# A graph-attention layer on one core: a smaller first piece of x, a later identity, and caps, results and a small fill moved

## The chip, the core and the metric

The kernel runs on one core of a Trainium2 chip. The metric is the device time of one execution in microseconds; the time before is the median of three runs.

## The reference

A graph-attention layer over N = 4096 nodes with 128 features, an ELU, a residual and a layernorm over the features (eps 1e-5):

```
h = inp @ W
s1 = h @ a1;  s2 = h @ a2
e = jax.nn.leaky_relu(s1[:, None] + s2[None, :], negative_slope=ALPHA)
att = jnp.where(adj > 0, e, NEG_INF)
att = jax.nn.softmax(att, axis=1)
h_prime = att @ h
return jax.nn.elu(h_prime)
...
x = _layernorm(x + _L0_gnn_ref(x, adj, L0_gnn_W, L0_gnn_a), axis=-1)
```

x is 4096 x 128 in fp32, adj is 4096 x 4096 in int32 (64 MB) with one entry in 256 set, ALPHA is 0.2.

## The kernel before

**The computation.** exp of the leaky sum is written as a maximum of two products, so that no exponential of a 4096 x 4096 matrix is needed. Up to factors that cancel in the softmax, the weight of neighbour j for row i is max(r_i, q_j) times a factor f_j, where r comes from s1 and q and f from s2. The factor f_j goes into y_j = f_j * h_j with f_j itself as a 129th column, so one matmul gives the weighted sum and its denominator. A mask tile holds a huge number (OPEN times the entry) where adj is 1 and 0 elsewhere, and p = min(max(r, q), mask) is one DVE instruction (`weigh`, line 748; `weigh_piece`, line 753, for part of the columns). r is capped at CUT so that it stays below the mask.

**Tiles and order.** The rows i are worked off in 4 chunks of 1024 (8 tiles of 128), and in each chunk the neighbours j in 32 steps of 128. A step is one p tile of 128 x 1024, and TensorE runs 8 matmuls for it (`add_up`, line 1106), one for each row tile, p as the stationary operand and y (129 columns) as the moving one; each fp32 matmul shows as two records in the trace. Sums stay in PSUM over the chunk. Two steps are a unit: 1 MB of adj comes in one transfer into `adj_ring` (4 units), ACT turns it into masks (`mask`, line 547), DVE makes two p tiles into `p_ring` (8 steps), TensorE uses them up and counts `p_used`.

**The beginning.** SP issues the weights, x_next, the further pieces of x and, between and behind them, adj; ACT issues x_head (columns 0 to 511 of the transposed x) and the identity. TensorE warms up, multiplies W by a (line 1043), and makes the h tiles (line 1051) as the pieces of x land. The scores s1 and s2 are copied by DVE (lines 700, 702); s1 of chunk 0 is split in three bf16 parts (DVE, lines 709 to 715), turned by a matmul with a bf16 copy of the identity (line 1066, the copy `ident_short` by ACT, line 515) and spread over all partitions by matmuls with `choose` (line 1074), and ACT copies it out (line 498). A maximum over the first two chunks' s2 (`early_top`) sets the scale of the first 16 steps of chunk 0; r for them is `early_r` (ACT, line 525, in two halves of 640 and 384 columns), and q is `early_q`. The first two masks (steps 0 and 1) are made by DVE (line 732), those of steps 2 and 3 by ACT (line 564), all later ones by ACT's `mask`. The first four steps go in pieces of 640 and 384 columns. The masks cap the first two steps at CUT themselves, so `early_r` is capped only ahead of step 2: in the loop over `k in range(PAIR, HALVED)` each half is capped (line 772) just before its first use there. ACT multiplies y by f tile by tile (line 537: 0, 1, 2, 3, then groups of four); GpSimd does the groups from tile 12 on (`spread_y`, line 390), the first of them as soon as ACT has counted `y_scaled`. ACT's order is `copy_h(0)` (lines 507, 509) behind `ident_short` and `sum_of_x(0)` (line 492).

**The chunks.** At the end of a chunk DVE takes the sums out (`totals`), and in the next chunk GpSimd, ACT and DVE do ELU, residual, layernorm and store beside the stream; the steps at which these come are set by constants (TOTALS_AT and so on) and by the position in `turn_of_steps`.

**The end.** The last chunk's last 12 steps are run tile by tile in six groups, `TAIL`: three tiles, then one at a time, so that the last stages of one group run beside the matmuls of the next. For a group, DVE takes floor and scale of the sums (lines 971 to 974), ACT opens h (line 661) and makes exp (line 666), DVE adds x and makes the moments (lines 981 to 1005), GpSimd makes rstd and shift (lines 465 to 470), and ACT writes the result (line 675) one group later; SP stores it (line 371). The last group's result is written by DVE (line 856). The matmuls of groups 3 and 4 wait until exp of groups 1 and 2 has read the bank that they share. Ahead of group 5 comes one matmul with a tiny `fill` (line 1173), which gives a row without neighbours the mean of h; `fill` is the sum of h in bf16 parts, made by DVE (lines 952 to 961) ahead of `last_totals(0)`.

Of the kernel before, what the change touches and what calls it, by code (L numbers as in the profile page):

```python
# [30 lines left out]
ALU = mybir.AluOpType  # L31
# [19 lines left out]
GROUPS = len(TAIL)  # L51
LATE = 4
# [5 lines left out]
FILL = 2.0 ** -115  # L58
WARM = 2 * P
# [24 lines left out]
PIECES = ((0, HALF), (HALF, ROWS), (ROWS, 2 * ROWS), (2 * ROWS, 3 * ROWS), (3 * ROWS, 3 * ROWS + HALF), (3 * ROWS + HALF, 4 * ROWS))  # L84
# [5 lines left out]
def gat_layer(nc, x_rows, x_head, x_next, x_c1, x_c2, x_c3, x_last, packed, identity, adj, out, r_dram):  # L90
    with ExitStack() as ctx:
# [384 lines left out]
        def _(act):  # L476
            act.dma_start(xT[:, 0:HALF], x_head).then_inc(xT_landed[0], 16)
            act.dma_start(ident[:], identity).then_inc(ident_landed, 16)
# [33 lines left out]
            act.wait_ge(w_landed, 16)  # L512
            nc.scalar.copy(choose[:], choice.unsqueeze(2).broadcast_to([LINES, TILES, P])).then_inc(choose_set, 1)
            act.wait_ge(ident_landed, 16)
            nc.scalar.copy(ident_short[:], ident[:]).then_inc(ident_short_set, 1)
            sum_of_x(0)
# [137 lines left out]
            for g in range(GROUPS):  # L654
# [14 lines left out]
                if g >= 1:  # L669
                    act.wait_ge(shift_ready, g)  # L670
                    if g == 1:
                        act.wait_ge(stored[c % 2], 16)
                    for n in TAIL[g - 1]:
# [7 lines left out]
        def _(dve):  # L681
# [72 lines left out]

            dve.wait_ge(early_qf_ready, 1)
            dve.wait_ge(first_mask, 1)
            dve.wait_ge(r_raw, 1)
            weigh_piece(0, HALVES[0]).then_inc(piece_ready, 1)
            dve.wait_ge(r_raw, 2)
            weigh_piece(0, HALVES[1]).then_inc(p_ready, 1)  # L760
            dve.wait_ge(first_mask, 2)
            weigh_piece(1, HALVES[0]).then_inc(piece_ready, 1)
            weigh_piece(1, HALVES[1]).then_inc(p_ready, 1)
            for k in range(PAIR, HALVED):
# [4 lines left out]
                for half, cols in enumerate(HALVES):  # L769
                    if k == PAIR:  # L770
                        dve.wait_ge(p_ready, PAIR)
                        nc.vector.tensor_scalar(early_r[:, cols], early_r[:, cols], CUT, None, ALU.min).then_inc(r_ready, 1)
                        dve.wait_ge(r_ready, half + 1)
                    weigh_piece(k, cols).then_inc(p_ready if half else piece_ready, 1)
# [117 lines left out]

            for c in range(1, CHUNKS):
# [36 lines left out]
                turn_of_steps(2, last_stages)  # L930
                if c < CHUNKS - 1:
                    turn_of_steps(TURNS - 1, None)
# [16 lines left out]

            high, low = fill[:, 0:P], fill[2 * PART:3 * PART, 0:P]  # L950
            dve.wait_ge(fill_set, 1)
            nc.vector.memset(fill_weights[0:3 * PART], FILL).then_inc(fill_ready, 1)
# [253 lines left out]
```

## Time and profile before

| | us |
|---|---|
| median of 3 runs | 251.34 |
| lowest, highest | 251.25, 252.07 |
| profiled execution, its own time | 251.40 |
| its span | 249.6 |
| TensorE busy (matmul) | 242.8, 97% of the span |
| DVE busy | 219.1, 88% |
| ACT busy | 150.6, 60% |
| GpSimd busy | 54.2, 22% |

The span runs from the first to the last instruction of the core; 1.8 us of the execution lie around it. All times below are from the start of the span. Matmuls overlap their weight loads, so a busy TensorE says only that one was in flight; how fast it goes is read from the starts.

### The profile page before, as it was taken

What the parts mean: (1) busy time and instruction counts of PE and PEld (TensorE: products, weight loads), DVE (VectorE), ACT (ScalarE), POOL (GpSimd) and SP (SyncE); (2) the same over time, 40 slices, a digit from 0 to 9 for tenths busy, and PEclk for the clock granted to TensorE, in tenths of its full rate; (3) what the DMA queues carried; (4) which work ended last, traced back from release to release, by engine and by line L of the source; (5) the groups of instructions that cost most, each with busy time, mean ns of one, the idle gap of its engine ahead of it and who ended that gap; (6) DMA issues with size and microseconds to landing.
All of it is one profiled execution on the core that took longest, in us unless ns stands there. A gap on an engine that the chain in (4) does not pass through costs nothing.

```text
span 249.6 us, 5510 instructions
## 1 busy us (share of the span) xinstructions
PE 242.8 (97%) x2148; PEld 240.3 (96%) x2148; DVE 219.1 (88%) x356; ACT 150.6 (60%) x142; POOL 54.2 (22%) x47
## 2 busy tenths in 40 slices
PE   7999999999999999999999999999999999999991
PEld 5999999999999999999999999999999999999991
DVE  1599899999999999997679999986769999999873
ACT  4789999986862197567444845574463853530361
POOL 0001026797005914000005004000004004100242
PEclk9999999999999999999999999999999999999999
DMA  7999999999999299999998797999887494200011
GB/s 229 359 429 415 425 410 384 399 398 416 424 428 427 121 311 427 404 425 431 396 311 319 244 354 263 328 404 379 310 332 273 142 412 189 84 3 0 0 55 34
DMA packets 13012, 75.47 MB, mean 302 GB/s; under 512 B 1456, under 2 KB 2496, under 8 KB 5056
## 3 DMA queue, kind: packets, MB, share of 16 engines
q1 hardware_dynamic: 11232, 69.61, 71.1%
q0 software_dynamic: 1472, 5.26, 6.0%
q10 hardware_dynamic: 288, 0.33, 0.4%
q8 instruction: 13, 0.21, 0.4%
q14 instruction: 7, 0.06, 0.1%
HBM read 73.08 MB, written 2.11 MB: 301 GB/s over the span
## 4 chain that ended last, share of the span: by engine, by line
PE 91%; DVE 3%; DMA 2%; issue 1%; POOL 1%; ACT 1%; DVEq 0%; POOLq 0%
PE ps L1106 86%; PE ps L1051 3%; DMA weights<-packed 2%; POOL rstd L466 1%; DVE resid L993 1%; DVE stats L1001 1%; DVE part_sum L987 1%; ACT res L675 0%; ACT exp_h L666 0%; DVE moments L1005 0%; DVE num L981 0%; PE ps L1074 0%; PE ps L1043 0%; POOL minus_mean L465 0%; POOL shift L470 0%
## 5 line engine op out<-in xcount | busy, mean ns | idle before, releaser
L1106 PE MATMUL ps<-y,p_ring 128*128 128x129 f32 (+1 forms) x1984 | 223.7, 275 | 0.0
L1106 PEld LDWEIGHTS ps<-y,p_ring 128*128 128x128 f32 x1984 | 222.5, 192 | 0.4
L748 DVE SCALAR_TENSOR_TENSOR p_ring<-r,q,mask_ring 128x1024 f32<-128x1024 f32 x108 | 141.8, 1358 | 13.5 <-PE ps L1106 13.3
L547 ACT ACTIVATE mask_ring<-adj_ring 128x2048 bf16<-128x2048 int32 x62 | 117.8, 1910 | 55.0 <-DVE p_ring L748 50.0
L435 POOL TENSOR_TENSOR h_new<-num,scale 128x1024 f32<-128x1024 f32 x3 | 14.4, 4796 | 82.5 <-issue 65.3
L748 DVE SCALAR_TENSOR_TENSOR p_ring<-early_r,early_q,mask_ring 128x1024 f32<-128x1024 f32 x12 | 16.4, 1409 | 0.0
L390 POOL TENSOR_TENSOR y<-y 128x512 f32<-128x512 f32 x5 | 7.8, 1579 | 31.1 <-ACT y L537 20.6
L560 ACT ACTIVATE exp_h<-h_new 128x1024 f32<-128x1024 f32 x3 | 3.2, 1058 | 16.9 <-POOL h_new L435 16.9
L446 POOL TENSOR_TENSOR rstd<-moments,power 128x8 f32<-128x8 f32 x3 | 7.8, 2595 | 22.9 <-issue 14.9
L661 ACT ACTIVATE open_h<-ps 128x128 f32<-128x128 f32 (+1 forms) x6 | 1.9, 310 | 15.3 <-DVE floored L971 14.2
L1051 PE MATMUL ps<-weights,xT 128*128 128x130 f32 x64 | 8.5, 281 | 0.0
L1051 PEld LDWEIGHTS ps<-weights,xT 128*128 128x128 f32 x64 | 7.6, 191 | 0.6 <-DVE weights L692 0.3
L1106 PE MATMUL ps<-y,xT 128*128 128x129 f32 x64 | 8.1, 275 | 0.0
L856 DVE TENSOR_SCALAR res<-resid,moments,rstd 128x128 f32<-128x128 f32 x25 | 6.8, 341 | 1.1 <-POOL rstd L466 1.1
L1106 PEld LDWEIGHTS ps<-y,xT 128*128 128x128 f32 x64 | 7.6, 192 | 0.0
L422 POOL TENSOR_SCALAR y<-y,drop 128x1032 f32<-128x1032 f32 x2 | 6.9, 3462 | 0.0
L465 POOL TENSOR_SCALAR minus_mean<-moments 128x1 f32<-128x1 f32 (+1 forms) x5 | 1.1, 227 | 24.1 <-DVE moments L1005 24.1
L753 DVE SCALAR_TENSOR_TENSOR p_ring<-early_r,early_q,mask_ring 128x640 f32<-128x640 f32 (+1 forms) x8 | 5.7, 747 | 0.4 <-ACT early_r L525 0.3
L845 DVE BATCH_NORM_STATS2 stats<-resid 128x6 f32<-128x128 f32 x24 | 4.9, 278 | 0.0
L748 DVE SCALAR_TENSOR_TENSOR xT<-r,q,mask_ring 128x1024 f32<-128x1024 f32 x4 | 4.9, 1276 | 0.0
L675 ACT ACTIVATE res<-resid,shift,rstd 128x128 f32<-128x128 f32 x7 | 3.2, 488 | 2.3 <-POOL shift L470 2.3
L827 DVE SCALAR_TENSOR_TENSOR num<-h_sum,empty,ps 128x128 f32<-128x128 f32 x16 | 4.4, 337 | 0.0
(130 smaller groups left out, 97.3 us busy)
## 6 DMA issues: line engine op xcount, KB each, us to landing
adj_ring<-adj SPq DMA_DIRECT2D x62, 1024.0 KB, 7.3
adj_ring<-adj SPq DMA_DIRECT2D x4, 512.0 KB, 8.8
x_sb<-x_rows POOLq DMA_DIRECT2D x4, 512.0 KB, 7.6
r<-r_dram POOLq DMA_DIRECT2D x3, 512.0 KB, 4.6
out<-res POOLq DMA_DIRECT2D x3, 512.0 KB, 7.9
xT<-x_c SPq DMA_DIRECT2D x2, 512.0 KB, 5.6
out<-res SPq DMA_DIRECT2D x5, 64.0 KB, 1.7
xT<-x_head ACTq DMA_DIRECT2D x1, 256.0 KB, 4.0
```

Source lines behind the costliest of these rows:

```text
L390: nc.gpsimd.tensor_tensor(y3[:, t, 0:P], y3[:, t, 0:P], f[:, t].unsqueeze(2).broadcast_to([P, Y_GROUP, P]), ALU.mult).then_inc(y_spread, 1)
L422: nc.gpsimd.tensor_scalar(y3[:, t, 0:YW], y3[:, t, 0:YW], drop[:], None, ALU.mult).then_inc(y_dropped, 1)
L435: nc.gpsimd.tensor_tensor(rows_of(h_new, tiles).rearrange("p (n c) -> p n c", c=P), rows_of(num, tiles).rearrange("p (n c) -> p n c", c=P) ...
L446: nc.gpsimd.tensor_tensor(rstd[:, t], moments[:, t, 1], power[:, t], ALU.pow).then_inc(rstd_ready, 1)
L547: nc.scalar.activation(mask_ring[:, s], adj_ring[:, s], ACT.Relu, scale=OPEN).then_inc(mask_ready, 1)
L748: nc.vector.scalar_tensor_tensor(p_tile, rows, q_col, m, ALU.max, ALU.min).then_inc(p_ready, 1)
L753: return nc.vector.scalar_tensor_tensor(p_ring[:, k, cols], early_r[:, cols], early_q[:, k:k + 1], m, ALU.max, ALU.min)
L827: u = nc.vector.scalar_tensor_tensor(num[:, n * P:(n + 1) * P], h_sum[:], empty[:, n:n + 1], a[:, n, 0:P], ALU.mult, ALU.add)
L845: u = nc.vector.bn_stats(stats[:, n, 0:6], resid[:, n * P:(n + 1) * P])
L856: u = nc.vector.tensor_scalar(res[:, c % 2, cols], resid[:, cols], moments[:, n, 0:1], rstd[:, n:n + 1], ALU.subtract, ALU.mult)
L1051: return nc.tensor.matmul(h_home(t), xT[:, t * P:(t + 1) * P], w_ext, start=True, stop=True)
L1106: m = nc.tensor.matmul(sums_of(c, k, n)[:, 0:YW], p_of(c, k)[:, n * P:(n + 1) * P], y_tile, start=(first and slot == 0), stop=True, skip_g ...
```

## The change

Six edits:

1. x's first piece on ACT's queue is two tiles (256 columns) instead of four; the next piece, on SP's queue, is six tiles. TensorE waits for the second piece ahead of tile 2.
2. ACT issues the identity's transfer only when the weights have landed, and `sum_of_x(0)` comes ahead of the bf16 copy of the identity.
3. The first half of `early_r` is capped right after the first piece of step 0, the second half behind the first piece of step 2 as before.
4. In the last chunk ACT writes the results of group 0 and of group 1 behind exp of group 2; those of groups 2, 3 and 4 stay behind exp of groups 3, 4 and 5.
5. DVE makes `fill` in chunk 1, behind the p tile of the fourth step of its fourth turn, instead of in the tail.
6. The last result waits for rstd alone; the waits for the moments and for the store that last used the buffer are dropped (rstd is made from the moments, and ACT waited for that store).

```diff
+RESULTS_BEHIND = ((), (), (0, 1), (2,), (3,), (4,))
+FILL_AT = 3
...
-PIECES = ((0, HALF), (HALF, ROWS), ...
+HEAD = 2 * P
+PIECES = ((0, HEAD), (HEAD, ROWS), ...
...
-            act.dma_start(xT[:, 0:HALF], x_head).then_inc(xT_landed[0], 16)
-            act.dma_start(ident[:], identity).then_inc(ident_landed, 16)
+            act.dma_start(xT[:, 0:HEAD], x_head).then_inc(xT_landed[0], 16)
             act.wait_ge(consts_set, 1)
...
             act.wait_ge(w_landed, 16)
+            act.dma_start(ident[:], identity).then_inc(ident_landed, 16)
             nc.scalar.copy(choose[:], choice.unsqueeze(2).broadcast_to([LINES, TILES, P])).then_inc(choose_set, 1)
+            sum_of_x(0)
             act.wait_ge(ident_landed, 16)
             nc.scalar.copy(ident_short[:], ident[:]).then_inc(ident_short_set, 1)
-            sum_of_x(0)
...
-                if g >= 1:
-                    act.wait_ge(shift_ready, g)
-                    if g == 1:
+                for done in RESULTS_BEHIND[g]:
+                    act.wait_ge(shift_ready, done + 1)
+                    if done == 0:
                         act.wait_ge(stored[c % 2], 16)
-                    for n in TAIL[g - 1]:
+                    for n in TAIL[done]:
...
+            def cap_rows(half):
+
+                if half == 0:
+                    dve.wait_ge(piece_ready, 1)
+                else:
+                    dve.wait_ge(p_ready, PAIR)
+                nc.vector.tensor_scalar(early_r[:, HALVES[half]], early_r[:, HALVES[half]], CUT, None, ALU.min).then_inc(r_ready, 1)
...
             weigh_piece(0, HALVES[0]).then_inc(piece_ready, 1)
+            cap_rows(0)
             dve.wait_ge(r_raw, 2)
             weigh_piece(0, HALVES[1]).then_inc(p_ready, 1)
             dve.wait_ge(first_mask, 2)
+            dve.wait_ge(r_ready, 1)
             weigh_piece(1, HALVES[0]).then_inc(piece_ready, 1)
...
-                    if k == PAIR:
-                        dve.wait_ge(p_ready, PAIR)
-                        nc.vector.tensor_scalar(early_r[:, cols], early_r[:, cols], CUT, None, ALU.min).then_inc(r_ready, 1)
-                        dve.wait_ge(r_ready, half + 1)
+                    if k == PAIR and half == 1:
+                        cap_rows(1)
+                        dve.wait_ge(r_ready, 2)
...
+            def split_mean():
+...
...
+                def spread_fill(k):
+                    if k == FILL_AT:
+                        split_mean()
+
                 if c < CHUNKS - 1:
-                    turn_of_steps(TURNS - 1, None)
+                    turn_of_steps(TURNS - 1, spread_fill if c == 1 else None)
...
-            dve.wait_ge(last_moments_ready, GROUPS)
             dve.wait_ge(last_rstd_ready, GROUPS)
-            dve.wait_ge(stored[c % 2], 16)
             normalise(c, TAIL[-1]).then_inc(final_res_ready, 1)
...
-                if t * P == HALF:
+                if t * P == HEAD:
                     pe.wait_ge(xT_landed[1], 16)
```

How the caps move, on DVE at the beginning of the stream (`early_r` is r, the rows of 640 columns are the first halves). Before:

```order
L732 TENSOR_SCALAR mask_ring<-adj_ring 128x1024
L753 SCALAR_TENSOR_TENSOR p_ring<-early_r,early_q,mask_ring 128x640
L753 SCALAR_TENSOR_TENSOR p_ring<-early_r,early_q,mask_ring 128x384
L753 SCALAR_TENSOR_TENSOR p_ring<-early_r,early_q,mask_ring 128x640
L753 SCALAR_TENSOR_TENSOR p_ring<-early_r,early_q,mask_ring 128x384
L772 TENSOR_SCALAR early_r<-early_r 128x640
L753 SCALAR_TENSOR_TENSOR p_ring<-early_r,early_q,mask_ring 128x640
L772 TENSOR_SCALAR early_r<-early_r 128x384
L753 SCALAR_TENSOR_TENSOR p_ring<-early_r,early_q,mask_ring 128x384
```

The same place after the change:

```order
L735 TENSOR_SCALAR mask_ring<-adj_ring 128x1024
L756 SCALAR_TENSOR_TENSOR p_ring<-early_r,early_q,mask_ring 128x640
L764 TENSOR_SCALAR early_r<-early_r 128x640
L756 SCALAR_TENSOR_TENSOR p_ring<-early_r,early_q,mask_ring 128x384
L756 SCALAR_TENSOR_TENSOR p_ring<-early_r,early_q,mask_ring 128x640
L756 SCALAR_TENSOR_TENSOR p_ring<-early_r,early_q,mask_ring 128x384
L756 SCALAR_TENSOR_TENSOR p_ring<-early_r,early_q,mask_ring 128x640
L764 TENSOR_SCALAR early_r<-early_r 128x384
L756 SCALAR_TENSOR_TENSOR p_ring<-early_r,early_q,mask_ring 128x384
```

The first cap has gone from ahead of step 2 to between the two pieces of step 0; the second is where it was.

How the results move, on ACT in the tail (`open_h` and `exp_h` once for each group, `res` the results). Before:

```order
L661 ACTIVATE open_h<-ps 128x384
L666 ACTIVATE exp_h<-ps,scale 128x128 x3
L661 ACTIVATE open_h<-ps 128x128
L666 ACTIVATE exp_h<-ps,scale 128x128
L675 ACTIVATE res<-resid,shift,rstd 128x128 x3
L661 ACTIVATE open_h<-ps 128x128
L666 ACTIVATE exp_h<-ps,scale 128x128
L675 ACTIVATE res<-resid,shift,rstd 128x128
```

After:

```order
L664 ACTIVATE open_h<-ps 128x384
L669 ACTIVATE exp_h<-ps,scale 128x128 x3
L664 ACTIVATE open_h<-ps 128x128
L669 ACTIVATE exp_h<-ps,scale 128x128
L664 ACTIVATE open_h<-ps 128x128
L669 ACTIVATE exp_h<-ps,scale 128x128
L678 ACTIVATE res<-resid,shift,rstd 128x128 x4
L664 ACTIVATE open_h<-ps 128x128
```

Group 0's three results, which stood ahead of `open_h` and `exp_h` of group 2, now stand behind them, together with group 1's one.

## Rows read from the trace of the kernel before

**Rows 1.** The chain that ended last, in order of time: start us, us, what
```profile
14.02 13.08 PE ps L1106 x112
...
60.04 170.64 PE ps L1106 x1528
...
236.77 0.03 issue
...
246.75 0.04 DVEq L1032
246.79 0.40 issue
```

**Rows 2.** Timeline of TensorE, three short windows: start us, us, engine, line, op, count
```profile
17.42 0.77 PE L1106 MATMUL ps<-y,p_ring 128*128 128x129 f32 x4
...
22.83 1.03 PE L1106 MATMUL ps<-y,p_ring 128*128 128x129 f32 x6
...
238.54 0.69 PE L1106 MATMUL ps<-y,p_ring 128*128 128x129 f32 x4
```

**Rows 3.** Timeline of all engines, 0 to 14 us, in brackets idle before and releaser
```profile
7.72 0.80 ACT L507 COPY y<-ps 128x768 f32<-128x768 f32 x1 [0.60 <-DVE scores L702]
...
9.43 0.61 PE L1074 MATMUL ps<-s_lines,choose 24*128 24x128 bf16 x8
...
12.22 0.69 DVE L732 TENSOR_SCALAR mask_ring<-adj_ring 128x1024 bf16<-128x1024 int32 x1 [0.29 <-DMA adj_ring<-adj]
...
12.97 0.88 DVE L753 SCALAR_TENSOR_TENSOR p_ring<-early_r,early_q,mask_ring 128x640 f32<-128x640 f32 x1
```

**Rows 4.** Timeline of DVE, 14 to 22 us
```profile
14.13 1.94 DVE L753 SCALAR_TENSOR_TENSOR p_ring<-early_r,early_q,mask_ring 128x384 f32<-128x384 f32 x3 [0.28 <-ACT early_r L525]
16.18 0.49 DVE L772 TENSOR_SCALAR early_r<-early_r 128x640 f32<-128x640 f32 x1
16.70 0.89 DVE L753 SCALAR_TENSOR_TENSOR p_ring<-early_r,early_q,mask_ring 128x640 f32<-128x640 f32 x1
...
19.77 1.28 DVE L748 SCALAR_TENSOR_TENSOR p_ring<-early_r,early_q,mask_ring 128x1024 f32<-128x1024 f32 x1
...
21.12 2.09 DVE L748 SCALAR_TENSOR_TENSOR p_ring<-early_r,early_q,mask_ring 128x1024 f32<-128x1024 f32 x1
```

**Rows 5.** Windows: stretch, length, busy by engine, PEclk, DMA share, GB/s
```profile
12.20:17.80 5.60, 5.60 (x50) 5.37 (x48) 5.11 (x8) 4.63 (x10) 0.00 (x0) 1.00 1.04 433
```

**Rows 6.** DMA issues, each in its own window: KB, us from issue to landing
```profile
weights<-packed SPq DMA_DIRECT2D x1, 134.0 KB, 3.8
...
ident<-identity ACTq DMA_DIRECT2D x1, 64.0 KB, 4.6
...
adj_ring<-adj SPq DMA_DIRECT2D x1, 1024.0 KB, 12.0
...
out<-res SPq DMA_DIRECT2D x1, 64.0 KB, 1.6
```

**Rows 7.** Timeline of ACT and GpSimd, 17 to 22 us
```profile
17.82 1.91 ACT L547 ACTIVATE mask_ring<-adj_ring 128x2048 bf16<-128x2048 int32 x1 [0.96 <-DMA adj_ring<-adj]
...
21.08 1.05 POOL L390 TENSOR_TENSOR y<-y 128x512 f32<-128x512 f32 x1 [20.63 <-ACT y L537]
```

**Rows 8.** Timeline of the tail, 236 to 245 us
```profile
236.79 1.26 ACT L675 ACTIVATE res<-resid,shift,rstd 128x128 f32<-128x128 f32 x3 [1.17 <-POOL shift L470]
...
238.12 0.35 ACT L666 ACTIVATE exp_h<-ps,scale 128x128 f32<-128x128 f32 x1
...
244.30 0.17 DVE L1014 RECIPROCAL scale<-ps 128x1 f32<-128x1 f32 x1 [0.52 <-PE ps L1106]
```

**Rows 9.** Timeline of DVE: chunk 1 at 114 us, and the fill's first and last instruction
```profile
114.11 2.65 DVE L748 SCALAR_TENSOR_TENSOR p_ring<-r,q,mask_ring 128x1024 f32<-128x1024 f32 x2 [0.93 <-PE ps L1106]
...
229.49 0.17 DVE L952 MEMSET fill_weights<- 96x128 bf16 x1
...
230.64 0.28 DVE L961 TENSOR_TENSOR fill<-fill_rest,fill_middle 32x128 bf16<-32x128 f32 x1
```

More of the change, by code:

```diff
@@ L83 @@
 EPS = 1e-5
-PIECES = ((0, HALF), (HALF, ROWS), (ROWS, 2 * ROWS), (2 * ROWS, 3 * ROWS), (3 * ROWS, 3 * ROWS + HALF), (3 * ROWS + HALF, 4 * ROWS))
+HEAD = 2 * P
+PIECES = ((0, HEAD), (HEAD, ROWS), (ROWS, 2 * ROWS), (2 * ROWS, 3 * ROWS), (3 * ROWS, 3 * ROWS + HALF), (3 * ROWS + HALF, 4 * ROWS))
 LEAD = 5
@@ L891, in _ @@
                     nc.vector.tensor_copy(h_sum[:], hsum_ps).then_inc(hsum_copied, 1)
+            def split_mean():
+                high, low = fill[:, 0:P], fill[2 * PART:3 * PART, 0:P]
+                dve.wait_ge(fill_set, 1)
+                nc.vector.memset(fill_weights[0:3 * PART], FILL).then_inc(fill_ready, 1)
+                nc.vector.memset(fill[0:PART, P:YW], float(N)).then_inc(fill_ready, 1)
+                nc.vector.tensor_copy(high, h_sum[:]).then_inc(fill_split, 1)
+                dve.wait_ge(fill_split, 1)
+                nc.vector.tensor_tensor(fill_rest[:], h_sum[:], high, ALU.subtract).then_inc(fill_split, 1)
+                dve.wait_ge(fill_split, 2)
+                nc.vector.tensor_copy(fill_middle[:], fill_rest[:]).then_inc(fill_split, 1)
+                dve.wait_ge(fill_split, 3)
+                nc.vector.tensor_copy(fill[PART:2 * PART, 0:P], fill_middle[PART:2 * PART]).then_inc(fill_ready, 1)
+                nc.vector.tensor_tensor(low, fill_rest[2 * PART:3 * PART], fill_middle[2 * PART:3 * PART], ALU.subtract
+                                        ).then_inc(fill_ready, 1)
             for c in range(1, CHUNKS):
@@ L948, in _ @@
             dve.wait_ge(lonely_ready, 1)
-            high, low = fill[:, 0:P], fill[2 * PART:3 * PART, 0:P]
-            dve.wait_ge(fill_set, 1)
-            nc.vector.memset(fill_weights[0:3 * PART], FILL).then_inc(fill_ready, 1)
-            nc.vector.memset(fill[0:PART, P:YW], float(N)).then_inc(fill_ready, 1)
-            nc.vector.tensor_copy(high, h_sum[:]).then_inc(fill_split, 1)
-            dve.wait_ge(fill_split, 1)
-            nc.vector.tensor_tensor(fill_rest[:], h_sum[:], high, ALU.subtract).then_inc(fill_split, 1)
-            dve.wait_ge(fill_split, 2)
-            nc.vector.tensor_copy(fill_middle[:], fill_rest[:]).then_inc(fill_split, 1)
-            dve.wait_ge(fill_split, 3)
-            nc.vector.tensor_copy(fill[PART:2 * PART, 0:P], fill_middle[PART:2 * PART]).then_inc(fill_ready, 1)
-            nc.vector.tensor_tensor(low, fill_rest[2 * PART:3 * PART], fill_middle[2 * PART:3 * PART], ALU.subtract
-                                    ).then_inc(fill_ready, 1)
             dve.wait_ge(x_landed[c % 2], 16 * (c // 2 + 1))
```

## The prediction

> **What bounds the kernel now.** I read the chain that ended last first. From 14.02 to the last matmul it is TensorE's stream of line 1106 almost alone, and its longest piece is 1528 records in 170.64 us [rows 1]: 0.1117 us each. An fp32 matmul leaves two records, a step of the stream (one 128-row block of neighbours, 8 tiles) sixteen, so a step lasts 1.787 us. DVE makes a step's p in 1.28 us, ACT the masks of two steps in 1.91. So time can only be won where the stream begins, where it halts, and after its last matmul. The clock is 1.00 in the stretch shown [rows 5] and full in every slice of the page.
>
> Halts: I looked for groups of matmuls that take longer than their count. Four records from 17.42 take 0.77 instead of 3 x 0.112 + 0.275 = 0.61, six from 22.83 take 1.03 instead of 0.83, and in the last pass four from 238.54 take 0.69 instead of 0.61 [rows 2]. The late record of the first is the stream's 33rd (14.00 + 33 x 0.112 is 17.7), the start of step 2; that of the second, at 23.26, starts step 5. The third is in the first matmul of group 4 (the tail's fifth of six). Together 0.16 + 0.20 + 0.08 = 0.44 us.
>
> Why they halt. Step 2: its first piece of p comes at 16.70 + 0.89 = 17.59, behind the cap at 16.18 [rows 4]. Step 5: its p starts at 21.12 and takes 2.09 instead of 1.28, because GpSimd's multiplication of y runs from 21.08 for 1.05 [rows 4, 7]; it ends at 23.21. Third: ACT makes exp of group 2 at 238.12 to 238.47, behind three results of group 0 (236.79, 1.26 us) [rows 8], and the matmuls of group 4 write into the bank that this exp reads.
>
> Now the beginning, where most of the diff is. The stream's first p starts at 12.97 behind the second mask on DVE's queue, and that mask (12.22, 0.69 us) had waited for adj's second half-unit (one step's 512 KB) to land [rows 3]. And p of step 4 starts at 19.77, when ACT's mask of unit 2 is done (17.82 + 1.91 = 19.73); ACT had waited 0.96 us for that unit to land [rows 4, 7], 12.0 us after its issue [rows 6]. The DMA engines are full from 12.2 to 17.8 (share 1.04, 433 GB/s) [rows 5]. So the beginning hangs on bytes of adj, not on x or the weights.
>
> **The change, part by part.** The sum is made against the profiled execution (251.40 us, span 249.6); it is 0.06 above the median of the runs, 251.34.
>
> *First piece of x, identity.* Ahead of the weights' landing the engines now carry 128 KB less of x and no identity. Half of x_head's 256 KB at 433 GB/s [rows 5] is 0.3 us, so the weights (3.8 us after their issue, at 4.5 [rows 6]) should come at about 4.2 instead of 4.5, and the h tiles, scores and maxima 0.3 us sooner. x_next grows by what x_head loses, so tiles 2 to 7 land no later than before. The bytes ahead of adj's units are the same in all, so adj's second half-unit lands at 12.2 and unit 2 at 17.8 as before; I allow 0.15 us either way for smaller packets. The second mask therefore still starts at 12.22, and what is won ahead of it becomes a longer wait: the stream begins at 14.0 as before, gain 0.
> The identity is issued on ACT's queue at about 4.25; the issue there pushes the cast of choose, which is needed only at 9.43 [rows 3]. How long it takes to land is not shown: at least 1.6 us (64 KB on idle engines at the end), at most the 4.6 us that it took before behind x_head [rows 6], so between 5.9 and 8.9. I take 7.3, since its 8 rows per engine now alternate with rows of x on full engines. ACT turns to it after the sum of x at about 7.0; the copy of h behind it has then 0.5 us to spare. At 8.9 it costs: 0.3 for the cast, 1.1 for the copy (0.80 of it for six tiles of eight [rows 3]), choose's matmuls at 10.3 instead of 9.43, the stream 0.85 later, and 0.85 - 0.36 = 0.5 at step 5, as the next part shows.
>
> *Caps of r.* The same two operations (0.49 and 0.35 us), earlier. The first fills the 0.28 us in which DVE waited for ACT [rows 4] and delays the pieces behind it by 0.2: the first piece of step 1 is ready at 15.7, TensorE asks for it at 15.86 (14.07 + 16 x 0.112). The first piece of step 2 is then ready at 17.1 and the halt of 0.16 goes. But DVE is then idle until 19.77, since p of step 4 still waits for its mask; p of step 5 still starts at 21.12 and still meets GpSimd's operation, which follows from the same mask by way of four ACT operations. It ends at 23.21, and step 5 begins at 23.26 as before. TensorE, which without a halt would be 0.16 + 0.20 = 0.36 us ahead there, loses that much in one place instead of two. **What the beginning and the caps win is given back there: net 0**, with 0.36 of gain and 0.5 of loss as ends.
>
> *Tiny fill.* Seven DVE instructions, 1.43 us (229.49 to 230.92) [rows 9], leave the tail and go into chunk 1, about 108 us. There DVE is up to 8 steps ahead and waits for TensorE to free a slot, at 114.11 for 0.93 us [rows 9]; with some 0.5 us of it a step it catches up within three steps, before the sums of the chunk. Cost 0. In the tail group 0 begins 0.2 us sooner, and nothing waits for it: DVE idles 0.52 us for the last matmuls in any case [rows 8]. Gain 0.
>
> *Results of groups 0 and 1 behind exp of group 2.* ACT makes exp of group 2 at about 237.0, so the third halt goes: **0.08 us**. The four results that move end by 239.1; group 3's exp (at 240.00 before) then waits at most 0.1, which DVE's 0.52 covers. The stores of groups 0 and 1 go 1 us later and have 6 us to spare.
>
> *Two waits dropped.* The final result waits for rstd; its semaphore comes at 246.75, the wait instruction on DVE ends at 246.79, and the result starts at 247.19: 0.40 us in which nothing is shown to run [rows 1]. With one condition left, the wait is carried by the result itself. Bounds: 0.40 if the gap belongs to the wait instruction; 0 if it belongs to the result. The chain's other handoff from GpSimd, to ACT at 236.77, takes 0.03 [rows 1]. I take **0.40**, as no other DVE operation here has such a gap in front of it; but ACT's, too, had the wait for the store in front of it, which speaks against.
> The Trainium skill (SBUF — State Buffer, "Who interferes with whom") lists tensor_scalar, which the result is, among the operations that can claim the port pair shared with GpSimd. If it is this claim, against GpSimd's rstd, that takes 0.40 us, the gap stays and the sum is 0.08; no row here shows which it is.
>
> Sum: 0 + 0 + 0.08 + 0.40 = 0.48. 251.40 - 0.48 = 250.9. A measurement of this kernel can tell about 0.3% (0.75 us) from no change, so this counts as no change.
>
> **The rivals.**
> *The gap stays.* The 0.40 us belongs to the result, not to the waits. Then the sum is 0.08: 251.3. For it: ACT's case above. Against: every other DVE operation of the last group starts 0.02 to 0.05 us after what it waits for.
> *p of step 5 comes first.* It starts 0.04 us after GpSimd's operation. If it came ahead, it would end at 22.4, TensorE would not halt at 23.26, and the 0.36 us would be kept: 250.6; if adj lands 0.15 sooner as well, 250.4. For it: 0.04 us is little. Against: both follow from the same mask by fixed steps, and the change moves neither. A DVE operation slowed by one of GpSimd's is what the rows show: 2.09 is 1.28 plus 0.8 of GpSimd's 1.05 [rows 4, 7]. The Trainium skill (SBUF — State Buffer, "SBUF: two separate sides") says that whichever of the two starts first has the shared pair for its whole instruction; by that the order of the two starts decides. The trace agrees as far as it goes, with GpSimd first and DVE 0.8 us longer.
> *The identity comes late: slower.* If each of its rows waits for many of x's, everything behind ACT's cast moves. A landing past 8.4 starts to cost at step 5, one past 8.9 makes the kernel slower than before, one past 9.6 (5.3 us after issue) by 0.75; at 9.8 the stream begins 1.8 us late, step 5 is 1.4 late: 251.4 + 1.4 - 0.5 = 252.3. Against: before, with x_head ahead of it on its own queue and x_next beside it, it landed 4.6 us after its issue [rows 6].
> *The change doesn't do what it says.* The weights land no sooner; since their time is not on the path to adj, the sum stays 250.9.
>
> **How the numbers follow.** Forecast 0.51; gap stays 0.22; p first or adj sooner 0.17; identity late 0.07 (most of it past the 0.75); other 0.03. The range goes from 250.4 (the second rival) to 251.6 (the gap stays, and 0.3 lost to a late identity or adj); past it lie most of the third rival and pieces of the second. The forecast's own range is 250.7 to 251.1. Faster by over 0.3% (under 250.6; not all of the second rival) and slower come from the same cases: faster 0.19, within 0.3% 0.75, slower 0.06.
>
> **What would show it.** Right: weights at 4.2; second mask still at 12.2 behind adj; no halt at 17.7; step 5 still at 23.26 with a longer halt in front of it, p of step 5 still 2.09; the split of the mean at 108 with no halt of TensorE; no halt at 238.5; the final result 0.04 after rstd. Wrong: a stream that reaches step 5 before 23.1; a cast of the identity that starts after 8; 0.4 us still in front of the final result.

## The result, and the profile after

The changed kernel takes 253.25 us (median of 9 runs, 252.83 to 255.72); the kernel before, run beside it, 251.59 (9 runs, 251.25 to 252.21). The ratio is 1.009, 95% interval 1.0071 to 1.011: slower by 1.66 us in the medians and by 2.3 in the means (253.96 against 251.65), where 250.9 with a range of 250.4 to 251.6 was forecast. The profiled execution is one of the longer ones, 254.52 us with a span of 252.7 and a mean granted clock of 0.992.

First the chain of waits (start us, us, what). Before, its first matmul of the stream stood at 14.02 [rows 1].

```profile
0.74 2.72 DMA weights<-packed
3.46 0.02 issue
3.48 7.35 DMA ident<-identity
10.83 0.02 issue
10.85 0.31 ACT ident_short L519
11.16 0.04 issue
11.20 0.23 PE ps L1082
...
12.22 0.60 PE ps L1090 x8
...
14.90 3.35 PE ps L1067 x22
18.24 12.51 PE ps L1122 x112
```

The end of the run now hangs on the identity: 64 KB, issued at 3.48, landed at 10.83. Before, it took 4.6 us [rows 6]. The stream begins at 18.08 (on the timeline), 4.1 us later than before, and choose's matmuls at 12.22 instead of 9.43 [rows 3].

The timeline shows who waited for it, and what the pieces behind it look like:

```profile
10.85 0.30 ACT L519 CAST ident_short<-ident 128x128 bf16<-128x128 f32 x1 [4.87 <-DMA ident<-identity]
11.05 0.79 ACT L509 COPY y<-ps 128x768 f32<-128x768 f32 x1
...
11.20 0.23 PE L1082 MATMUL ps<-ident_short,s_parts 128*24 128x128 bf16 x1 [1.85 <-ACT ident_short L519]
...
16.51 0.89 DVE L756 SCALAR_TENSOR_TENSOR p_ring<-early_r,early_q,mask_ring 128x640 f32<-128x640 f32 x1 [0.44 <-ACT early_q L534]
```

ACT sits idle 4.87 us, TensorE 1.85. The stream's first p follows ACT's `early_q` (16.19 + 0.29), at the end of the chain behind the identity. Before, it had two things to follow, 0.02 us apart: the second mask, which had waited for adj (12.22 + 0.69) [rows 3], and `early_q`, which hangs on x. The timeline of the kernel before has the latter too:

```profile
12.64 0.29 ACT L531 ACTIVATE early_q<-scores,early_q_bias 128x16 f32<-128x16 f32 x1
```

The windows of this run (stretch, length, busy by engine, granted clock, DMA share, GB/s) show a second loss:

```profile
9.20:11.20 2.00, 0.15 (x2) 0.00 (x1) 0.27 (x1) 0.35 (x2) 0.00 (x0) 1.00 0.99 360
...
11.20:12.70 1.50, 1.35 (x13) 1.06 (x13) 0.87 (x6) 0.99 (x3) 0.00 (x0) 1.00 1.05 421
12.70:14.50 1.80, 1.80 (x13) 1.75 (x11) 0.63 (x2) 1.80 (x3) 0.00 (x0) 0.64 1.04 424
14.50:16.40 1.90, 1.90 (x10) 1.90 (x10) 1.11 (x4) 1.07 (x4) 0.00 (x0) 0.50 1.05 442
16.40:18.05 1.65, 1.65 (x16) 1.65 (x15) 1.50 (x3) 1.62 (x6) 0.00 (x0) 0.94 1.02 432
18.05:24.00 5.95, 5.95 (x56) 5.95 (x55) 5.91 (x10) 5.95 (x10) 0.45 (x1) 1.00 0.69 260
```

TensorE did almost nothing from 9.2 to 11.2. Its granted clock was still 1.00 when it took up work again, then fell to a mean of 0.64 and to 0.50, the 1.2 GHz level: 10 matmul records in 1.9 us at 14.5, where the full clock makes 17 (the run with the busy TensorE below). It was back when the stream began. Before, the clock stood at 1.00 there [rows 5].

What is left of the 4.1 us: the span is 3.1 us longer. 0.5 us came back in the tail, as its timeline shows:

```profile
240.85 0.37 ACT L669 ACTIVATE exp_h<-ps,scale 128x128 f32<-128x128 f32 x1
241.12 1.63 ACT L678 ACTIVATE res<-resid,shift,rstd 128x128 f32<-128x128 f32 x4
...
241.30 1.06 PE L1122 MATMUL ps<-y,xT 128*128 128x129 f32 x8
...
250.34 0.35 DVE L868 TENSOR_SCALAR res<-resid,moments,rstd 128x128 f32<-128x128 f32 x1 [0.66 <-POOL rstd L469]
```

The four results stand behind exp of group 2, and group 4's eight records in x take 1.06 with no halt among them: the 0.08 us of before [rows 2] are gone. The last result starts 0.66 us after DVE's last work; in the kernel before it was 1.07. The halts at steps 2 and 5, 0.36 us together, don't occur either, since all masks are there long before so late a stream asks for them. 4.1 - 0.36 - 0.08 - 0.41 = 3.2, against the 3.1 of the span.

### The profile page after: what moved, and what is told of

Its sections match the earlier page's. It is cut to its first block, busy times and chain, and to the rows that moved or that the text cites. A ratio compares the mean times of both kernels' runs of the same rounds, so it can differ in the third digit from the quotient of the medians.

```text
span 252.7 us, 5509 instructions
## 1 busy us (share of the span) xinstructions
PE 244.8 (97%) x2148; PEld 242.6 (96%) x2148; DVE 217.9 (86%) x356; ACT 150.4 (60%) x142; POOL 56.2 (22%) x47
## 4 chain that ended last, share of the span: by engine, by line
PE 92%; DMA 4%; DVE 1%; issue 1%; POOL 1%; ACT 0%; POOLq 0%; DVEq 0%
PE ps L1122 89%; DMA ident<-identity 3%; PE ps L1067 2%; DMA weights<-packed 1%; POOL rstd L469 0%; PE ps L1090 0%; PE ps L1104 0%; DVE num L999 0%; DVE resid L1011 0%; DVE res L868 0%; ACT ident_short L519 0%; DVE stats L1019 0%; DVE part_sum L1005 0%; PE ps L1082 0%; POOL minus_mean L468 0%
## 5 line engine op out<-in xcount | busy, mean ns | idle before, releaser
L393 POOL TENSOR_TENSOR y<-y 128x512 f32<-128x512 f32 x5 | 9.7, 1948 | 34.4 <-ACT y L540 23.1
L664 ACT ACTIVATE open_h<-ps 128x128 f32<-128x128 f32 (+1 forms) x6 | 1.9, 313 | 16.8 <-DVE floored L989 15.2
L1067 PE MATMUL ps<-weights,xT 128*128 128x130 f32 x64 | 10.6, 325 | 0.0
L1067 PEld LDWEIGHTS ps<-weights,xT 128*128 128x128 f32 x64 | 9.7, 234 | 0.6 <-DVE weights L695 0.3
L1057 PE MATMUL ps<-warm 128*128 128x256 bf16 x15 | 3.4, 419 | 1.1 <-DVE warm L685 1.1
```

The costliest lines, as they stand in the source:

```text
L393: nc.gpsimd.tensor_tensor(y3[:, t, 0:P], y3[:, t, 0:P], f[:, t].unsqueeze(2).broadcast_to([P, Y_GROUP, P]), ALU.mult).then_inc(y_spread, 1)
L1067: return nc.tensor.matmul(h_home(t), xT[:, t * P:(t + 1) * P], w_ext, start=True, stop=True)
```

## The experiments

All medians are of runs beside the kernel before on the same chip. The experiments form three sets, and differences are taken within a set: the first four (kernel before 251.68 us); waits, caps and GpSimd held (251.64); the last four (251.61). My theory: the identity waits for the transfers issued ahead of it, also for those on the other queue, and its late landing is all of the loss. The rivals: another edit costs as well; the clock is what costs.

**Identity early.** The changed kernel, with the transfer where it was before.

```diff
+            act.dma_start(ident[:], identity).then_inc(ident_landed, 16)
             act.wait_ge(consts_set, 1)
...
             act.wait_ge(w_landed, 16)
-            act.dma_start(ident[:], identity).then_inc(ident_landed, 16)
```

> The change with one edit undone: the identity is again issued right behind x's first piece. Theory (late identity): the whole loss comes from its issue behind the weights; it lands at 5.3 to 5.8 us as before, TensorE does not idle ahead of the turn of s1, its records stay at 0.112 us, the stream begins at 14.0, step 5 still halts for p behind GpSimd's operation, and the time is the one predicted for the change, 250.9 us (0.5 under before, ratio 0.998). Rival (the smaller first piece or the moved caps cost something): the time stays above 252 us.

251.30 us (250.76 to 251.93), ratio 0.998 [0.9966, 0.9994]: 0.38 under the kernel before, and relative to it 2.04 under the changed one. The identity takes 3.7 us. So its place costs more than the whole loss. But the stream begins at 15.11 in the profiled run, 1.1 us later than before, and TensorE's timeline says what it had waited for:

```profile
8.19 1.61 PE L1067 MATMUL ps<-weights,xT 128*128 128x130 f32 x12 [1.02 <-DMA xT<-x_c]
```

x's third piece lands at 8.15 there, where it had been there at 6.84 before. Something else in the change makes the other transfers late. The kernel before, traced a second time, had it at 6.94 and its stream from 13.9, so chance is an unlikely cause.

**Identity late, alone.** The kernel before with only that line moved; the bf16 copy stays ahead of `sum_of_x(0)`.

```diff
-            act.dma_start(ident[:], identity).then_inc(ident_landed, 16)
             act.wait_ge(consts_set, 1)
...
             act.wait_ge(w_landed, 16)
+            act.dma_start(ident[:], identity).then_inc(ident_landed, 16)
```

> The kernel before with one edit of the change alone: the identity is issued on ACT's queue when the weights have landed (at about 4.5 us, a little later than in the change). Theory: that edit alone makes the kernel slower by 2 to 4 us (253.5 to 255.5); the identity lands 6 us or more after its issue, at 10.5 to 12. Rival: it needs the smaller first piece to do harm, and the time stays within 0.5 us of 251.5.

256.58 us (4 runs), ratio 1.0195 [1.0164, 1.0226]: 4.9 us slower. The identity, issued at 4.14, takes 6.5 us with four tiles in the first piece. Two things make this dearer than in the changed kernel:

```profile
10.69 0.30 ACT L515 CAST ident_short<-ident 128x128 bf16<-128x128 f32 x1 [5.10 <-DMA ident<-identity]
10.89 1.05 ACT L491 ACTIVATE x_copy<-xT 128x1024 f32<-128x1024 f32 x1
11.85 0.18 ACT L491 ACTIVATION_READ_ACCUMULATOR x_copy<-xT 128x1 f32 x1
11.94 0.78 ACT L506 COPY y<-ps 128x768 f32<-128x768 f32 x1
```

The sum of x stands between the cast and the copy of h, so the copy starts at 11.94 instead of the changed kernel's 11.05; and the granted clock was 0.51 from 13.8 to 16.8, with means of 0.984 to 0.989 in all four runs. The stream begins at 19.0. So the second half of edit 2, the sum of x first, takes 1.05 us out of ACT's way here: the copy starts 0.9 us later although the identity landed 0.16 us sooner.

**Fewer transfers ahead.** The changed kernel, in which SP waits for the weights ahead of its third transfer of x, the fourth of the six (512 KB), so that this piece is issued beside the identity, and adj and the rest behind it.

```diff
+            sp.wait_ge(w_landed, 16)
```

> The change, with one wait added on SP: x's piece of chunk 2 and everything behind it is issued only when the weights have landed, so that fewer transfers are ahead of the identity in order of issue while the engines stay busy with x's pieces of chunks 0 and 1. Theory A (the hardware queues' transfers are served in the order of issue, across ACT and SP): the identity lands with the neighbours of its issue, at 6 to 8 us instead of 10.8, TensorE idles 0.3 us at most, and the time is 250.7 to 251.5. Theory B (its 512-byte rows lose against 4 KB rows of the other queue): it still lands at 10 or later and the time stays at 253 or more.

251.15 us, ratio 0.9973 [0.996, 0.9986]. The identity is still issued by ACT on landing of the weights, at 3.36, and lands at 8.49 instead of 10.83. DMA by kind of queue (packets, MB, share), ACT's queue being q10; the changed kernel from 4.0 to 7.4 us, in which the identity has been issued and not landed, and from 7.4 to 9.0:

```profile
q1 hardware_dynamic: 272, 0.99, 90.4%
```

```profile
q1 hardware_dynamic: 115, 0.43, 83.0%
q10 hardware_dynamic: 51, 0.03, 6.2%
```

and this experiment from 6.0 to 8.5:

```profile
q1 hardware_dynamic: 216, 0.79, 95.2%
q10 hardware_dynamic: 137, 0.06, 8.5%
```

In the changed kernel no packet of the identity moves until 7.6, 4.1 us after its issue, while SP's queue is served; then its packets come mixed with SP's. In the two other runs that issue it late without this hold (the one before this and the one after) its first packet comes at 7.7 and 7.8, in this one at 5.75. It lands at 10.83, just behind adj's first half-unit (issued at 2.62, landed 10.65). The order is not strict: a piece of x issued 0.39 us ahead of the identity landed at 11.34. In this experiment the identity lands at 8.49, beside the piece issued 0.01 us ahead of it (8.32). So with fewer transfers issued ahead on the other queue it lands sooner: the theory is borne out, though 5.1 us still passed. That its rows are small can't be the whole reason: they are as small here.

**A busy TensorE.** The changed kernel with 18 idle bf16 matmuls while it waits for the identity.

```diff
+FILLER = 18
...
+                    for _ in range(FILLER):
+                        nc.tensor.matmul(filler_ps, warm[:, 0:P], warm[:], start=True, stop=True)
```

> The change, with 18 idle matmuls (bf16, 256 columns, zeros) put where TensorE waits for the identity's copy, so that it does not stand idle there. Theory: part of the loss is TensorE's clock, which falls to half after the idle 2 us; with the filler the records from 12.7 on are 0.112 us apart, the stream begins at 16.5 to 16.7 instead of 18.1 and the profiled time falls by 1.0 to 1.6 us against the change's 254.5, with all runs near 252.8. Rival: the clock is not it; the records stay at 0.215 and the time does not fall.

253.28 us, all 9 runs between 252.76 and 253.67; ratio 1.0056 [1.0038, 1.0074]. The same windows as above:

```profile
12.70:14.50 1.80, 1.80 (x17) 1.64 (x14) 1.07 (x3) 1.80 (x3) 0.00 (x0) 1.00 1.05 430
14.50:16.40 1.90, 1.90 (x17) 1.88 (x17) 1.46 (x4) 1.81 (x6) 0.00 (x0) 1.00 1.03 435
```

The clock stays, and the stream begins at 16.79 instead of 18.08: 1.3 us is what the clock cost in the profiled run of the changed kernel. But its median doesn't move (253.28 against 253.25). Of the changed kernel's nine runs, the four at 254.4 and above have a mean clock of 0.987 to 0.993, the five near 253 one of 0.996 or 0.997, which the kernel before also shows. So the clock is most likely behind the upper runs, though only one of them has a trace (the kernel before had one mean of 0.993 too, at 251.62 us). It is not behind the 1.66 us of the medians. The means do hold it: 2.3 us over the kernel before, 1.5 with the filler (253.22 against 251.74).

**The two waits alone,** dropped in the kernel before.

```diff
-            dve.wait_ge(last_moments_ready, GROUPS)
             dve.wait_ge(last_rstd_ready, GROUPS)
-            dve.wait_ge(stored[c % 2], 16)
```

> The kernel before with only the two waits ahead of the last result dropped. Theory: the idle time ahead of the last result falls from 1.07 to 0.66 us and the time by 0.4 us (ratio 0.9984), less than one comparison can tell surely. Rival (the gap belongs to the result): idle 1.07 as before, no gain.

250.99 us, ratio 0.9963 [0.9947, 0.9978]. In the profile of this experiment:

```profile
246.84 0.35 DVE L856 TENSOR_SCALAR res<-resid,moments,rstd 128x128 f32<-128x128 f32 x1 [0.66 <-POOL rstd L466]
```

0.66 us of idle time against the 1.07 of the kernel before: 0.41 us. The medians differ by 0.65 and the interval is 0.55 to 1.3 us, so the gain is sure; but 0.41 lies just outside it, and no row of the trace shows the rest. The four-tile run below, in which these waits are dropped too, gains 0.72 in all, so I hold to the trace's 0.41 and leave the rest open.

**The caps alone,** moved in the kernel before.

```diff
             weigh_piece(0, HALVES[0]).then_inc(piece_ready, 1)
+            cap_rows(0)
...
-                    if k == PAIR:
-                        dve.wait_ge(p_ready, PAIR)
...
+                    if k == PAIR and half == 1:
+                        cap_rows(1)
```

> The kernel before with the caps of r moved, nothing else. Theory: the halt ahead of step 2 (0.16 us) goes, the halt at step 5 grows by as much, and the time is that of before within 0.2 us. Rival (the late cap is a real cost): the time falls by 0.16 us or more and step 5 starts sooner relative to its mask; or the pieces of step 1 come late and it rises.

251.53 us, ratio 0.9995 [0.9984, 1.0007]. The halt at step 2 is gone. DVE's timeline:

```profile
14.24 0.49 DVE L761 TENSOR_SCALAR early_r<-early_r 128x640 f32<-128x640 f32 x1
...
19.85 1.28 DVE L748 SCALAR_TENSOR_TENSOR p_ring<-early_r,early_q,mask_ring 128x1024 f32<-128x1024 f32 x1 [0.22 <-ACT mask_ring L547]
...
21.20 3.29 DVE L748 SCALAR_TENSOR_TENSOR p_ring<-early_r,early_q,mask_ring 128x1024 f32<-128x1024 f32 x2
```

p of step 4 still waits for its mask, and p of step 5 still takes 2.10 us (the row holds two tiles). Net 0, as foreseen, but the halts aren't those foreseen. A small one comes at step 1, 0.06 us, where the first piece of p is ready at 16.06, no sooner than TensorE wants it (16.21, the step's first record). And the one at step 5 is not larger but only 0.03 us, at 23.56: the stream begins at 14.35, 0.35 us later than before, its first p (13.32) behind `early_q` and not behind the mask (12.30 to 13.00). The second record of step 5, at 23.56, is only 0.08 us later than before.

**GpSimd held.** The identity-early kernel, in which GpSimd's first multiplication of y waits until p of step 8 is made.

```diff
+            pool.wait_ge(p_ready, 9)
```

> The change with the identity issued early again, and in addition GpSimd's first multiplication of y held until p of step 8 is made. Theory (p of step 5 halts the stream because GpSimd's operation has the shared port pair): p of step 5 takes 1.28 us, the halt at step 5 goes, the time falls by 0.25 to 0.4 us against that version without the wait (ratio to before about 0.9970). Rival: p of step 5 is bound by its mask, or the collision only moves to another step's p; the halt stays or comes back within three steps.

251.23 us, ratio 0.9977 [0.9967, 0.9987]. DVE's timeline without the hold, then with it:

```profile
22.18 3.29 DVE L751 SCALAR_TENSOR_TENSOR p_ring<-early_r,early_q,mask_ring 128x1024 f32<-128x1024 f32 x2
```

```profile
21.92 1.28 DVE L752 SCALAR_TENSOR_TENSOR p_ring<-early_r,early_q,mask_ring 128x1024 f32<-128x1024 f32 x1
```

Two p tiles in 3.29 us without it, of which the first takes 2.10, and 1.28 with it; the halt at step 5 is gone, and none comes later. The overlap with GpSimd is therefore the cause of that halt. The medians, 0.03 us apart relative to the kernel before, don't resolve the 0.25 us of the halt.

**The smaller first piece alone,** in the kernel before.

```diff
-PIECES = ((0, HALF), (HALF, ROWS), ...
+HEAD = 2 * P
+PIECES = ((0, HEAD), (HEAD, ROWS), ...
...
-                if t * P == HALF:
+                if t * P == HEAD:
```

> The kernel before with the smaller first piece alone: two tiles on ACT's queue, six on SP's, identity and all else as before. Theory: the smaller first piece brings the weights forward (landing 3.4 to 3.6, before 4.2 to 4.5), but the transfers behind it come later: the second piece of x past 7.7 (before 6.9), the second half-unit of adj at 12.6 to 13.3 (before 12.1 to 12.2), so the stream begins at 14.5 to 15.1 instead of 14.0, the halt at step 5 stays, and the time is 0.3 to 0.9 us above the kernel before (ratio 1.001 to 1.004). Rival: what came later in the identity-early run was the work of another edit or of chance; then adj's second half-unit lands at 12.2, the stream begins at 14.0 and the ratio is 1.000 or a little less.

252.05 us (10 runs), ratio 1.0014 [1.0001, 1.0027]: 0.44 us slower. The weights land at 3.45 (before 4.2 and 4.5 in two profiles), but x's third piece at 8.01, adj's second half-unit at 12.92 and unit 2 at 18.51 (6.84, 12.20 and 17.80 before); the stream begins at 14.96, and there is no halt at step 5, against what I expected. The timeline shows what the first p follows:

```profile
12.95 0.69 DVE L733 TENSOR_SCALAR mask_ring<-adj_ring 128x1024 bf16<-128x1024 int32 x1
...
13.61 0.29 ACT L532 ACTIVATE early_q<-scores,early_q_bias 128x16 f32<-128x16 f32 x1
...
13.93 0.88 DVE L754 SCALAR_TENSOR_TENSOR p_ring<-early_r,early_q,mask_ring 128x640 f32<-128x640 f32 x1 [0.29 <-ACT early_q L532]
```

The mask, late as it is, is done at 13.64; DVE waits 0.29 us more for `early_q`. Its chain is as late as x's third piece made TensorE (the scores of chunk 1 are complete 0.96 us later than before, the first p comes 0.96 us later). So the smaller first piece delays the stream by way of x, not of adj. DMA from 4.0 to 5.5 us, in the kernel before, in the changed one and in this one, with the share of the engines' time by queue:

```profile
DMA packets 314, 0.62 MB, mean 417 GB/s; under 512 B 40, under 2 KB 138, under 8 KB 314
...
q1 hardware_dynamic: 191, 0.56, 96.3%
q10 hardware_dynamic: 123, 0.07, 14.3%
```

```profile
DMA packets 105, 0.37 MB, mean 249 GB/s; under 512 B 14, under 2 KB 14, under 8 KB 105
...
q1 hardware_dynamic: 105, 0.37, 91.3%
```

```profile
DMA packets 211, 0.50 MB, mean 334 GB/s; under 512 B 35, under 2 KB 92, under 8 KB 211
...
q1 hardware_dynamic: 139, 0.47, 97.4%
q10 hardware_dynamic: 72, 0.03, 7.0%
```

Behind the smaller first piece fewer and larger packets move just when those of SP's long pieces begin, and 0.12 to 0.25 MB less is moved in that stretch, 0.3 to 0.6 us of transfer time at 417 GB/s. The engines are hardly idle there: by their packets' time they are as busy as before in this run and little less in the changed one, but they move less in that time. In this run that stretch accounts for 0.3 us of the 0.7 by which adj's second half-unit and unit 2 are late, and of the 1.2 by which x's third piece is. Where the rest comes from, and why the packets take longer, no run tells. It isn't the size of the piece alone: x's third piece is as late (7.79) in the identity-late run with its four tiles, and it lands at 6.98 and 6.65 with the smaller piece when SP holds its further transfers back.

**All but the first piece and the identity.** The changed kernel with four tiles first and the identity early.

```diff
-HEAD = 2 * P
+HEAD = HALF
...
+            act.dma_start(ident[:], identity).then_inc(ident_landed, 16)
             act.wait_ge(consts_set, 1)
...
             act.wait_ge(w_landed, 16)
-            act.dma_start(ident[:], identity).then_inc(ident_landed, 16)
```

> The changed kernel with the first piece of x back at four tiles and the identity issued at once again, so only the edits of caps, results, fill and waits are left. Theory: second half-unit of adj at 12.2, stream begins at 14.0 to 14.4, no halt at 17.7 but one at step 5, no halt at 238.5, result 0.03 after rstd: 0.41 + 0.08 = 0.5 us under the kernel before, ratio 0.998 (the run with the two waits alone gave 0.9963, so 0.996 is possible). Rival (the smaller first piece pays by the earlier weights): this one is slower than the identity-early run with the smaller piece, ratio over 0.998.

250.89 us, ratio 0.9971 [0.9959, 0.9983]: 0.72 under the kernel before. The profiled run is the slowest of its six (251.40) and missed one expectation: its stream begins at 14.81 although adj's second half-unit landed at 11.86. There the scores came late (DVE's copy at 8.21, where the next experiment has 7.34), so that the maximum behind them set the start, and step 5 met no halt. TensorE was slow at its first h tiles: five matmul records from 5.90 to 6.75, 0.215 us apart, where the next experiment has nine in a stretch as long. That is the spacing of the half clock in the changed kernel, but the windows show a granted clock of 1.00 there, so its cause is open. The path through x's tiles and the one through adj are thus close to each other, and here the one through x ended last by 0.4 us.

**The same with GpSimd held.**

```diff
+            pool.wait_ge(p_ready, 9)
```

> The same with GpSimd's first multiplication held until p of step 8 is made, so that it doesn't meet p of step 5. Theory: p of step 5 takes 1.28 us instead of 2.1, no halt at step 5, and TensorE keeps the 0.36 us of the two halts: 0.3 us under the run without the hold, ratio to the kernel before 0.9965. Rival: the multiplication meets a later p tile or comes late for y, and TensorE halts there instead: no gain, or a halt of over 0.3 at step 12 or later.

250.65 us (250.37 to 250.94), ratio 0.9964 [0.995, 0.9977], the fastest of all: 0.96 under the kernel before. The stream begins at 14.07 and has no halt at steps 2 and 5 and none in the last pass. Its gain over the run before, 0.24 us, lies within the intervals, and the profile of that run had no halt at step 5 that the hold could have saved; so this pair doesn't price the halt.

**Both holds,** on the changed kernel.

```diff
+            sp.wait_ge(w_landed, 16)
...
+            pool.wait_ge(p_ready, 9)
```

> The changed kernel (smaller first piece, identity behind the weights) with SP waiting for the weights ahead of its third piece of x, as in the run with the holds, and GpSimd's first multiplication held until p of step 8. Theory: identity lands at 8.5, second half-unit at 12.4, stream begins at 14.4, no halt at step 5: 0.1 to 0.3 us under the run with the holds alone, ratio 0.9965. Rival: as in the run before this, a new halt takes the place of the old one.

251.05 us, ratio 0.9979 [0.997, 0.9988]: identity at 8.24, stream from 14.39, no halt at step 5. No better than the hold on SP alone (0.9973), and 0.4 us behind the four-tile kernel with GpSimd held.

The kernel before once more, for a second profile, took 251.30 us: the same halts, p of step 5 in 2.06 us, its stream from 13.9.

## Why the prediction was wrong

The loss in three parts, each relative to the kernel before in its own set of runs:

| | us |
|---|---|
| caps, results, fill, waits (four-tile run) | -0.72 |
| smaller first piece on top (identity-early run less four-tile run) | +0.34 |
| identity behind the weights on top (changed kernel less identity-early run) | +2.04 |
| sum, the changed kernel | +1.66 |

The first two parts are medians with intervals of some 0.3 us to either side, taken on two chips; the smaller piece alone gave +0.44.

*Identity: the step that failed.* I bounded its landing by "at most the 4.6 us that it took before", took 7.3 us as the time of landing and 8.9 as the worst. It landed at 10.83, 7.35 us after its issue. The 4.6 us of before was no bound: there it was issued behind x_head and the weights alone, with x_next beside it; here it came behind five of SP's that were still out (2.2 MB in all), its own queue being empty. I had argued that its rows "alternate with rows of x on full engines"; for 4.1 us none of its packets moved at all, and they alternated with SP's only after that. My rival "the identity comes late" had the price right: by its sum, 252.3 at a landing of 9.8, a landing of 10.83 gives 253.3 with a stream 2.8 us late, and the median is 253.25; the run with the busy TensorE, free of the clock's part, has the stream 2.8 us late. So the path behind the landing was right and only the landing was missed. What was wrong is its chance of 0.07 and the range that left it out.
The Trainium skill (DMA: Bandwidth & Descriptors, "Queues, rings and completion order") says that each DMA engine goes round among the queues that it has work for. By that rule the identity, alone on its queue, would have been served in turn with SP's as soon as it was in its queue. The trace shows 272 packets of SP's queue and none of ACT's in 3.4 us, so either the rule fails here or the identity wasn't in its queue yet. The Trainium skill (Perfetto Trace Analysis, "DMA Instruction — HWDGE (DVE, Sync)") says that the block that generates descriptors is shared by the issuing engines and locked by one at a time. Waiting there could look like this, but ACT's issue of the identity took 0.36 us, from 3.48, and ACT worked on at 3.88; no run here shows the block, so where the transfer waited stays open.

*First piece: failed too, smaller.* The weights should have come at 4.2; they came at 3.46. The premise was "the beginning hangs on bytes of adj, not on x or the weights". That was half of a tie: in the trace that it was read from, the second mask was done at 12.91 and `early_q`, at the end of x's path, at 12.93. In every trace of this case the first p starts 0.03 or 0.04 us behind `early_q`, and with the smaller piece, SP not held, x's third piece lands at 7.7 to 8.15 instead of 6.84, a landing that the prediction had no term for. Also, "the bytes ahead of adj's units are the same in all, so adj's second half-unit lands at 12.2" is wrong: in the profiled executions it landed at 12.59 in the changed kernel and at 12.9 to 13.3 in the three runs where the smaller piece came with an early identity. The same bytes were ahead, but less was moved in the same time. My allowance of 0.15 us was too small by 0.2 to 0.9; in time the smaller piece costs 0.3 to 0.4 us.

*TensorE's clock: a term I didn't have.* The late identity left TensorE idle for 1.85 us, and the fall of the clock behind that cost 1.3 us more in the profiled run. The medians don't hold it; the means do, with some 0.8 us.

*Caps: the net of 0 was right, the way there not quite.* The halt at step 2 goes, but the one at step 5 was said to grow and shrank to 0.03 us, as the stream of that run began 0.35 us later. What was right is that p of step 5 fixes where step 5 begins; GpSimd's multiplication is shown to be what lengthens it. In the changed kernel itself the question doesn't arise, since the late stream hides both.

*Fill: right as far as shown; no run moves it alone.* It stands at 113.45 to 114.88 in chunk 1, and TensorE has no halt there:

```profile
113.45 0.17 DVE L909 MEMSET fill_weights<- 96x128 bf16 x1
...
114.60 0.28 DVE L918 TENSOR_TENSOR fill<-fill_rest,fill_middle 32x128 bf16<-32x128 f32 x1
```

*Results: right,* 0.08 us in the trace, too little for the medians to show. *Waits: right in the trace,* 0.41 us against 0.40; the medians say 0.65. Two of the three DVE waits were implied, and yet they cost: the gap belonged to the wait, not to the result. With that, the rival in which the result meets GpSimd for the shared ports falls.

## What to carry to other kernels

Here a transfer's landing depended on what had been issued ahead of it on the other queue too, and how long it had taken when it was issued first was no bound: before moving a small transfer that others wait for, list everything issued before its new place, by time. Keep it early, or make the other queue hold; here the weights landed no sooner without the identity ahead of them (3.46 against 3.49), and the kernel paid 2 us. A smaller first piece pays only if the pieces behind it move as fast as before; check where the next two land, not only the first. And where two paths end within 0.02 us of each other, a trace names only one of them: before calling one free, move the other in the sum as well.

## What the runs showed of the hardware

- A transfer of 64 KB on ACT's queue landed 3.7 to 4.6 us after its issue when it was issued right behind x_head, 4.6 and 5.1 behind two of SP's still out and beside a third, and 6.5 to 7.35 behind SP's pieces of x and its first adj; in the last case no packet of its queue moved from its issue to 7.6 us.
- TensorE's granted clock was at the 1.2 GHz level from 14.5 to 16.4, after 1.85 us without work up to 11.20, and full again at 18.05. By times and mean clocks this happened in four of nine runs of one and the same kernel; with 18 idle matmuls in the gap no run was as long.
- p of 128x1024 on DVE takes 1.28 us alone, and 1.92 to 2.10 with GpSimd's multiplication beside it. Where GpSimd's came 0.54 us ahead of it (20.82 against 21.36, in the four-tile run), both were longer: GpSimd's 1.38 instead of 1.05 (it had begun beside p of step 4), and p of step 5 1.93.
- Three waits in a row ahead of an instruction of DVE, two of them long fulfilled, cost 0.41 us more than one: 1.07 or 1.08 us of idle time in five profiles with them, 0.66 or 0.67 in nine without.
